# Taking 68 of 82 warm-up matmuls out of a fused attention and mixture-of-experts layer

**Profile.** The page is one execution under the profiler, slowest core; times in us unless marked ns, Lnnn a source line. Parts: engine busy times, 40 slices in busy tenths (PEclk is TensorE's granted clock), DMA queues, the critical chain, the costliest instruction groups (busy, mean ns, idle before and its releaser), DMA issues.

```text
span 316.5 us, 4616 instructions
## 1 busy us (share of the span) xinstructions
PE 282.9 (89%) x1222; PEld 176.7 (56%) x1223; DVE 105.2 (33%) x276; ACT 93.4 (29%) x190; POOL 149.4 (47%) x184
## 2 busy tenths in 40 slices
PE   6999999547689999999999999999999999999920
PEld 2477787323335566565565565665665665656610
DVE  2699635989702122122122121221221221221200
ACT  1354665217113222222222223222222222222200
POOL 2024857628640554644654554545545546545240
PEclk9999999958799999999999999999999999999995
DMA  6806991644475677676243243333432432433221
GB/s 240 290 5 258 319 364 56 207 143 129 137 259 150 179 187 211 184 189 153 50 66 83 51 68 79 57 71 70 65 82 52 66 83 50 66 83 53 29 21 14
DMA packets 21266, 38.95 MB, mean 123 GB/s; under 512 B 2308, under 2 KB 15492, under 8 KB 21128
## 3 DMA queue, kind: packets, MB, share of 16 engines
q1 hardware_dynamic: 13192, 24.66, 23.8%
q0 software_dynamic: 8064, 14.16, 23.3%
HBM read 27.79 MB, written 11.02 MB: 123 GB/s over the span
## 4 chain that ended last, share of the span: by engine, by line
PE 73%; DMA 9%; DVE 7%; POOL 4%; issue 3%; ACT 1%; SPq 0%; POOLq 0%; DVEq 0%
PE bank L811 35%; PE bank L818 17%; PE bank L825 4%; DMA out<-stateT,to_now 4%; DMA work<-h_gb_rows,from_now 3%; POOL wmod L442 3%; PE bank L685 2%; PE bank L800 2%; PE bank L673 2%; PE bank L688 2%; DMA wmod<-wmod_in 2%; PE bank L651 2%; PE bank L705 2%; PE bank L642 1%; POOL out L466 1%
## 5 line engine op out<-in xcount | busy, mean ns | idle before, releaser
L811 PE MATMUL bank<-experts,work 128*128 x288 | 129.7, 593 | 0.6 <-ACT work L610 0.6
L811 PEld LDWEIGHTS bank<-experts,work 128*128 128x128 f32 x288 | 51.9, 190 | 52.4 <-issue 52.4
L466 POOL DMA_INDIRECT out<-stateT,to_now x36 | 57.7, 1604 | 29.2 <-POOL to_now L449 29.2
L818 PE MATMUL bank<-experts,work 128*128 x288 | 68.2, 380 | 0.9 <-ACT work L622 0.9
L1110 DVE TENSOR_TENSOR work<-work,bank 128x512 f32<-128x512 f32 x36 | 24.8, 688 | 124.3 <-PE bank L811 124.3
L818 PEld LDWEIGHTS bank<-experts,work 128*128 128x128 f32 x288 | 52.0, 190 | 7.1 <-issue 1.6
L459 POOL DMA_INDIRECT work<-h_gb_rows,from_now x36 | 36.6, 1016 | 29.1 <-POOL from_now L449 27.2
L622 ACT ACTIVATE work<-bank 128x512 f32<-128x512 f32 x36 | 21.5, 597 | 64.8 <-PE bank L825 63.0
L1117 DVE SCALAR_TENSOR_TENSOR stateT<-bank,slot_gate,work 128x256 f32<-128x256 f32 x36 | 17.4, 484 | 51.1 <-PE bank L818 45.9
L618 ACT ACTIVATE work<-bank 128x512 f32<-128x512 f32 x36 | 21.5, 597 | 41.4 <-PE bank L811 40.3
L449 POOL COPY to_now<-row_to 128x1 uint32 (+1 forms) x36 | 6.6, 183 | 57.1 <-DVE stateT L1117 52.2
(11 more groups left out here) (131 smaller groups left out, 220.3 us busy)
## 6 DMA issues: line engine op xcount, KB each, us to landing
experts<-w_in SPq DMA_DIRECT2D x24, 512.0 KB
h_gb_rows<-mod_all SPq DMA_DIRECT2D x4, 512.0 KB, 3.9
out<-x SPq DMA_DIRECT2D x4, 512.0 KB, 6.1
h_gb_rows<-h SPq DMA_DIRECT2D x4, 512.0 KB, 3.8
wmod<-wmod_in SPq DMA_DIRECT2D x2, 768.0 KB, 5.8
mod_all<-mod_rows SPq DMA_DIRECT2D x1, 1536.0 KB, 6.3
x<-x_in SPq DMA_DIRECT2D x2, 512.0 KB, 5.3
x<-x_in SPq DMA_DIRECT2D x1, 1024.0 KB, 9.3
```

The lines of the kernel that those rows point to most:

```text
L466: pool.indirect_dma_start(out, bass.IndirectOffsetOnAxis(ap=to_now[:, :], axis=0), y_gated[h % 2], None, compute_op=ALU.add).then_inc(y_ad ...
L811: last = pe.matmul(ps[:, :], rowsT[:, k * P:(k + 1) * P], w[:, bass.ds(off + m + k * I, I)], start=(k == 0), stop=(k == KD - 1))
L818: last = pe.matmul(y_ps[:, 0:D], actT[:, k * P:(k + 1) * P], w[:, bass.ds(off + W2 + k * D, D)], start=(k == 0), stop=(k == KI - 1))
```

**Timings so far.**

| what | before |
|---|---|
| median of three runs | 318.34 us |
| the profiled execution, its span | 316.5 us |
| TensorE matmuls, busy | 282.9 us, 89% of the span |
| GpSimd, busy | 149.4 us, 47% |
| VectorE, busy | 105.2 us, 33% |
| up projections (L811), 288 matmuls | 129.7 us busy, 593 ns each |
| warm-up matmuls (L667), 82 | 23.7 us busy, 452 ns each |
| share of TensorE in the chain that ended last | 73% |

**Reference program.**

```python
h = _layernorm(x) * (1 + ca) + sa
x = x + ga * _L0_attn_ref(h, B, C, D)      # tanh(h B^T) C^T + D h
h = _layernorm(x) * (1 + cb) + sb
logits = h @ gate_w.T                      # 2048 tokens, 8 experts
mult, sel = _route(logits)                 # top 2 of 8, with gates
act = _silu(h @ w1[e].T) * (h @ w3[e].T)   # for the chosen experts e
x = x + gb * sum(mult * (act @ w2[e].T))
```

**Modification.** Five of the six calls of `keep_warm` go: 6, 5 and 10 matmuls around the last two batches' logits, 28 behind the ranks, and 19 behind the table. The 14 at the start stay. Sixteen empty lines at the top of the file go too.

```diff
                 if b >= 2:
                     logits(b - 2)
-            keep_warm(6)
             pe.wait_ge(logits_out, BATCH - 2)
             logits(BATCH - 2)
             transpose_xhat2(BATCH - 1)
-            keep_warm(5)
             pe.wait_ge(logits_out, BATCH - 1)
             logits(BATCH - 1)
-            keep_warm(10)
...
             last.then_inc(rank_ready, 1)
-            keep_warm(28)
...
             last.then_inc(table_ps_ready, 1)
-            keep_warm(19)
```

**Effect.** Change in run time: +0.74%.

The kernel without the 68 matmuls takes 320.65 us, the median of 20 runs (318.86 to 322.3); the kernel before took 318.08 us in its 20 runs beside them (316.77 to 321.05). The ratio is 1.0074, with a 95% interval of 1.0053 to 1.0095: slower by 1.7 to 3.0 us, about 2.35 us by the ratio.

What follows compares the result with a forecast made beforehand. From about 91 us to its end the kernel was taken as bound by TensorE working through the expert tiles. 318.34 us plus 2.1 for a first tile at half clock gave 320.4 us, 8 chances in 10 between 318.4 and 322.8.

Steps and rivals of the forecast that it cites:

- TensorE bounds the expert tiles, so a late first tile moves the end: From about 91 us to the end: TensorE works tile after tile, so any first-tile delay moves the end by as much.
- None of the 68 lies on the path, so nothing is gained by their time: Before the first tile: the gather, landing at 90.01 us, releases it; removing the 68 matmuls gains nothing by their time.
- The table is hardly later: Table's matmuls before the gather: the last group already ran mostly at half clock, so the table is hardly later.
- The clock is at half when the rows land: First tile: without the 19 matmuls TensorE idles from 84 to 90 us and meets it at 1.2 GHz.
- The clock rises 3.5 to 5.6 us behind the first transposes, which costs 1.4 to 2.5 us: First tile: projections at half clock about 2.5 to 4.5 us, half lost, plus 0.2 us for the transposes.
- The strongest way to the other side: First gather or GpSimd's table quicker beside quiet TensorE, clock up early: 317.8 us; no own chance, faster by over 1% 0.03.

**Why the prediction was right, and where a step was too narrow.**

320.4 us was predicted, between 318.4 and 322.8; 320.65 us was measured. The main cause of the 2.35 us: without the 19 matmuls behind the table TensorE idles for 5.8 us while the first rows are gathered, and meets the first expert tile (the first 128 gathered rows) at 1.2 GHz instead of 2.4 GHz. The eight up projections of that tile take 5.42 us instead of 3.71, its two transposes 0.70 instead of 0.45; together 1.96 us in the two traces. With these 19 put back alone the kernel took 318.54 us beside 318.45 us of before, and the projections 3.70 us; with these 19 alone taken out it took 319.99 us, and the projections 6.29 us.

- **TensorE bounds the expert tiles, so a late first tile moves the end.** Right, but for two late gathers. The second tile's projections start 1.35 us later than before (the rows had landed 0.61 us earlier, so 1.96 - 0.61), the last tile's 1.58 us, and the span is 1.5 us longer. In between the shift went to 2.09 us where TensorE waited for a gather in the kernel after (until 119.02 us), and back to 1.58 us where it waited for one in the kernel before (until 146.57 us).
- **None of the 68 lies on the path, so nothing is gained by their time.** Right. 12.4 us of TensorE's busy time went and nothing came of it. GpSimd still released the last table group. One reading was wrong: the 28 matmuls behind the ranks did not all end well before the table's operands came. In the trace of before the first table group starts at 76.78 us, right as they end, 28.90 us behind the second batch's logits; without them it is 28.72 us. These 0.2 us cost nothing, since the second group starts 31.27 us behind those logits in both traces. And in the trace with the last 19 put back alone the gather took 3.7 us and the rows landed near 88.9 us, before the 19 ended at 89.14 us: with a quick gather the 19 do reach the path, there by 0.2 us at most.
- **The table is hardly later.** Right: its last eight matmuls, wholly at half clock, took 0.96 us in the chain, 0.92 before, and started 35.15 us behind the second batch's logits in both traces.
- **The clock is at half when the rows land.** Right: 0.50 up to 94.2 us in the trace after. Of the clock in the front the prediction said nothing; it fell there some 9 us earlier than before, and the last logits took 3.55 us instead of 1.92. With the 19 back and the front as it was after the change, the ratio was 1.0010: the front's loss is absorbed. VectorE's first operation on the logits ended 0.1 us after the same GpSimd operation whether it started at 53.20 or at 54.05 us, and the last logits, though longer, ended 3 us before VectorE came to them.
- **The clock rises 3.5 to 5.6 us behind the first transposes, which costs 1.4 to 2.5 us.** This term was too narrow at its upper end: its bounds were the two rises of the trace of before, and these did not bound the others. In the four traces in which the first tile ran cold, that is at half clock (all 68 out; the last 19 alone out; ten, and five, alone put back behind the table), the rise came 4.7, 6.5, 6.9 and 5.0 us behind the transposes, and the projections took 5.42, 6.29, 6.55 and 5.57 us. The loss against 3.71 and 0.45 us is 1.96, 2.83, 3.03 and 2.11 us, so its middle is nearer 2.5 than 2.1; the measured 1.7 to 3.0 us holds both. Half of the time from the start of the projections to the rise is lost in each of the four, within 0.04 us, as the prediction had it; what sets the moment of the rise stays open. The Trainium skill, page "TensorE: Matmul & The Clock Gate", Part 1, says that how many matmuls run at the low clock before it rises differs from run to run of the same kernel. No run here shows that for one kernel, since the 4.7 to 6.9 us are of four kernels with one trace each.
- **The strongest way to the other side**, a quieter gather and an early clock, 317.8 us: the gather did land 0.61 us earlier in the one trace, but 0.31 us of that is an earlier start that the change did not make, and the gather took 3.65 to 5.37 us in the four traces with a cold tile and 4.55 and 3.7 us in the two with all 19 matmuls beside it, so no speed-up by a quiet TensorE can be read from it. The first tile ran cold in the trace after and the median is on the slow side.

**What to carry to other kernels.**

In this kernel warm-up matmuls were worth what the first dense stretch behind them loses at the low clock, about 2.35 us once, and only those that reach up to that stretch: the 19 in the last wait, put back alone, gave the loss back (318.54 us beside 318.45), and the 49 in earlier waits, kept alone, left a loss of 0.7 to 2.8 us, since the clock fell again in the sparse work between. Let them run nearly up to the moment at which the data lands, as the 19 did, which ended at 89.37 us for rows that landed at 90.01. Ten, which ended 2.9 us ahead of a late landing, lost the gain in the one traced run. And read a wait's worth from the chain, not from the busy share: 12.4 us of TensorE's work went, and the kernel was longer for it.

**What the hardware showed that was not expected.**

The clock fell under an engine that the records show as busy: in the trace after, matmul records fill 51.0 to 54.4 us (the logits' 128x8 products and 128x128 transposes) behind 1.6 us of idleness, and the clock went to half near 53.2 us. In the kernel before, with eleven warm-up matmuls in the two gaps around that stretch, it stayed at 1.00 up to about 62.6 us. Only this difference is shown, and not which part of it made the clock fall, the idleness or the kind of matmuls.

It also kept its level into idleness and then fell at the worst moment: in the trace with ten matmuls it stood at 1.00 from 88 to 90 us with no matmul at all and was at 0.50 from 91 us, when the tile's work had begun. The first tile lost 3.03 us in that trace, more than in the one trace with no warm-up matmuls behind the start (1.96 us).
